# Taking eight unread TensorE products out of an early-fusion transformer block

## The chip, the cores and the metric

One Trainium2 chip, all 8 of its cores, each running the same program on its own eighth of the images. The metric is the device time in microseconds (us) of the slowest core. Engines: PE (TensorE matmul), PEld (its weight load), DVE (VectorE), ACT (ScalarE), POOL (GpSimd), SP (SyncE, which here only issues DMAs).

## The reference

64 images of 96x96x3 are cut into 36 patches of 16x16, each patch is projected from 768 values to 192, and 32 text tokens per image are appended: 68 tokens of 192 per image. One block follows: a linear attention with random features, then a feed-forward net.

```python
h = concat([patches @ W + b, txt], axis=1)            # (64, 68, 192)
# attention on layernorm(h), 12 heads of 16, 64 random features
q, k, v = split_heads(x @ Wq), split_heads(x @ Wk), split_heads(x @ Wv)
qp = exp(q' proj - diag - rowmax) + EPS               # 64 features per head
kp = exp(k' proj - diag - imagemax) + EPS
out = qp (kp^T v) / (qp sum(kp))
h = h + out @ Wo
h = h + gelu(layernorm(h) @ in_weight^T + in_bias) @ out_weight
```

## The kernel before

A core has 8 images, in two groups of 4 (272 tokens each). Every engine has one hand-written instruction list; the order in it is the order of execution, and semaphores (`wait_ge`, `then_inc`) tie the lists together. Group 1's steps are laced between those of group 0. Products whose exactness matters are made in several passes of the faster float type: an operand is split into a high part and a rest (`w0_hi`, `w0_lo`; `w1_hi`, `w1_lo`), and `project_qk` (L840), `values` (L854), `project_o` (L959) and `up` (L982) sum five passes.

The front of TensorE's list: `warm_up` (L795) issues 16 products of a zeroed tile; `embed` (L800) projects the patches, with 12 more zero products between the three parts in which its input arrives; then `transpose_x(0)` turns the normalized tokens, and `project_qk(0, 0..2)` makes queries and keys, followed by `values(0, ...)`. What feeds this part:

- SP issues the DMAs of the weights `w0_raw`, `w1_raw` (L293 to L295). ACT makes `w0_hi`, `w1_hi` (L497) as they land, and then copies the transposed tokens out (`transposed_hi`, L437 and L439).
- DVE normalizes (L589), makes `w0_lo`, `w1_lo` for queries and keys (L704), takes the transposed tokens' rest (L596, L599), and then adds the bias to the third embedded tile (`embedded(2)`, L569) and takes its moments (L575, L582).
- POOL makes the reciprocal deviations (`root`, L330 and L333) and after the fourth of them the rests of the value weights (`split_w`, L384), for which `values(0, 0)` waits.

The second place: `context_of(1, 1, 2)` (L932) is the last contraction of keys and values of group 1. ACT copies its result out (`copy_context(1, 1)`, L476), and `attend(1, 0)` (L940, its products are L946) multiplies the query features with it. `transpose_x2(0)` (products at L825) and `attend(1, 1)` follow, then the feed-forward of group 0: `up` (L1003) and `down` (L1018), laced with the rest of group 1's attention, and after that the feed-forward of group 1.

Between these steps stand calls of `keep_clock(n, bank)` (L849): n products of 128x128 weights with 384 columns of `w0_hi`, each written over the same PSUM bank, which nothing reads before another product starts that bank anew.

Of the kernel before, what the change touches and what calls it, by code (L numbers as in the profile page):

```python
# [13 lines left out]
P = 128  # L14
# [7 lines left out]
DIM, HEADS = 192, 12  # L22
# [76 lines left out]
def build_program(nc, front_x, rest_x, x_second, txt, w_all, proj_t, w1_t, b1, w2, out, out_left):  # L99
    with ExitStack() as ctx:  # L100
        def sb(name, shape, dt=F32):
            return ctx.enter_context(nc.sbuf_tensor(name, shape, dt))
# [9 lines left out]
        w0_hi, w0_lo = sb("w0_hi", [P, 4 * DIM], F32R), sb("w0_lo", [P, 4 * DIM], F32R)  # L112
# [70 lines left out]
        banks = ctx.enter_context(nc.psum_tensor("banks", [P, 8, 512], F32))  # L183
# [248 lines left out]
        def _(act):  # L432
# [66 lines left out]
            def split_ffn(n):  # L499
                _, value, hi, _ = FFN_PARTS[n]  # L500
                for cols in FFN_HALVES:
                    nc.scalar.activation(hi[:, cols], value[:, cols], ACT.Copy).then_inc(ffn_hi, 1)  # L502
# [279 lines left out]
        def _(pe):  # L782
# [46 lines left out]
            def transpose_x(g):  # L829

                def tokens(which):
                    return lambda bank: bank[:, 0:GT].rearrange("p (b s) -> p b s", b=G)[:, :, which]

                transpose_tiles(xt_mm[0][g], *XT_BANKS[g],
                                ((2 * g + 1, slice(0, P), tokens(slice(PATCHES, SEQ)), g + 1),
                                 (2 * g, slice(0, P), tokens(slice(0, MAIN)), tiles_through(1 if g == 0 else 3)),
                                 (LEFT_SLOT, slice(g * QUAD, g * QUAD + G * LEFT), tokens(slice(MAIN, PATCHES)),
                                  tiles_through(2))))
# [7 lines left out]
                    last = nc.tensor.matmul(banks[:, QK_BANKS[g][c], 0:GT], wt, x, start=(n == 0), stop=(n == 4))  # L846
                last.then_inc(qk_mm[g], 1)

            def keep_clock(n, bank):  # L849

                for _ in range(n):
                    nc.tensor.matmul(banks[:, bank, 0:2 * DIM], w0_hi[:, 0:P], w0_hi[:, 0:2 * DIM], start=True, stop=True)

            def values(g, t):  # L854

                x = [xt[g][:, k, KEY_TILES[t]] for k in range(3)]
                at = t % 2 * DIM
                for n, (wt, x) in enumerate(passes(2 * DIM, 3 * DIM, x)):
                    last = nc.tensor.matmul(banks[0:KEY_ROWS[t], V_BANKS[g][t // 2], at:at + DIM], x, wt,  # L859
                                            start=(n == 0), stop=(n == 4))  # L860
                if t > 0:
                    last.then_inc(v_mm[g], 1)
# [163 lines left out]
            for t in range(len(EMBEDDED)):  # L1026
                embed(t)
            pe.wait_ge(w_hi, 1)
            keep_clock(1, 5)
            pe.wait_ge(const_chain, 2)  # L1030
            transpose_x(0)
            keep_clock(4, 5)
            pe.wait_ge(xt_hi[0][0], 2)
            pe.wait_ge(w0_ready, 1)
            pe.wait_ge(w1_ready, 1)
# [102 lines left out]
            queries(1, 5)  # L1138
            context_of(1, 1, 2)

            keep_clock(3, 6)
            pe.wait_ge(qp_exp[1], PAIRS)
            attend(1, 0)
            transpose_x2(0)
# [85 lines left out]
```

## Time and profile before

| | |
|---|---|
| median of 3 runs | 96.83 us (96.73, 96.83, 97.54) |
| the profiled execution, its own time | 96.95 us |
| span of its slowest core (core 6), first to last instruction | 95.2 us |
| spans of the 8 cores | 92.8 to 95.2 us |
| mean granted TensorE clock of the cores | 0.995 to 1.000 of full speed |
| PE busy on core 6 | 87.5 us (92%), 639 records |
| DVE, ACT, POOL busy on core 6 | 52.1, 36.6, 25.1 us |

The span is shorter than the time by what lies around the first and last instruction, 1.75 us here. Busy PE time is an upper bound, as the ends of pipelined matmuls are modelled; start-to-start distances say more. A product of plain float32 operands leaves two matmul records (`attend(1, 0)` has 12 products and 24 records), one of the faster type leaves one.

### The profile page before, as it was taken

How to read it: one execution, taken by the hardware profiler on the slowest of the kernel's cores; microseconds unless marked ns; L12 is line 12 of the kernel's file. 1: busy time of each engine (PE TensorE's matmuls, PEld its weight loads, DVE VectorE, ACT ScalarE, POOL GpSimd, SP SyncE). 2: the span in 40 equal slices, each digit the busy share in tenths (PEclk: the TensorE clock that was granted, in tenths of full speed). 3: DMA queues.
4: the chain of work that ended last, by engine and by line, in shares of the span. 5: the costliest groups of instructions: out<-in, count | busy, mean ns of one | idle time of the engine just before them, and what ended most of it. 6: DMA issues, size and time to landing. Idle time of an engine off the chain costs nothing.

```text
span 95.2 us, 1700 instructions; the slowest of 8 cores (92.8 to 95.2 us)
## 1 busy us (share of the span) xinstructions
PE 87.5 (92%) x639; PEld 73.9 (78%) x639; DVE 52.1 (55%) x129; ACT 36.6 (38%) x95; POOL 25.1 (26%) x68
## 2 busy tenths in 40 slices
PE   4999799759999999989999999998999999999970
PEld 4989578548678847458999999997999979878540
DVE  4497364852598726999678253773544746000040
ACT  2300003683258096043346933629546033732000
POOL 6996333089600058900300030013000040000000
PEclk9999999999999999999999999999999999999999
DMA  1999999933665677200000000000000000200002
GB/s 32 287 193 275 281 248 228 211 103 88 161 162 121 137 170 176 54 0 0 0 0 0 3 7 0 0 0 0 7 0 0 0 0 7 83 0 0 0 5 93
DMA packets 3736, 7.46 MB, mean 78 GB/s; under 512 B 992, under 2 KB 1680, under 8 KB 3728
## 3 DMA queue, kind: packets, MB, share of 16 engines
q1 hardware_dynamic: 3312, 7.12, 30.2%
q10 hardware_dynamic: 416, 0.23, 0.9%
q8 instruction: 5, 0.08, 0.4%
q14 instruction: 3, 0.02, 0.1%
HBM read 4.02 MB, written 0.43 MB: 47 GB/s over the span
## 4 chain that ended last, share of the span: by engine, by line
PE 63%; DMA 11%; DVE 9%; ACT 6%; SPq 5%; issue 2%; POOL 1%; DVEq 0%; ACTq 0%
PE banks L1018 12%; DMA raw<-w_all 11%; PE banks L1003 8%; PE banks L932 7%; PE banks L946 6%; PE banks L875 4%; PE banks L876 3%; PE banks L877 3%; PE banks L859 3%; PE banks L967 3%; DVE nb L650 3%; SPq L294 2%; PE banks L904 2%; PE banks L825 2%; ACT v L453 2%
## 5 line engine op out<-in xcount | busy, mean ns | idle before, releaser
L631 DVE TENSOR_REDUCE bounds<-banks 91x8 f32<-91x512 f32 (+1 forms) x18 | 11.5, 680 | 3.8 <-PE banks L877 3.8
L685 DVE TENSOR_TENSOR h<-banks,h 128x384 f32<-128x384 f32 (+2 forms) x7 | 3.0, 440 | 13.2 <-PE banks L1018 10.8
L932 PE MATMUL banks<-v,kp 91*128 91x68 f32 (+1 forms) x72 | 9.4, 266 | 0.0
L932 PEld LDWEIGHTS banks<-v,kp 91*128 91x128 f32 (+1 forms) x72 | 9.2, 192 | 0.1
L1003 PE MATMUL banks<-qk_hi,up_hi 128*128 128x256 f32 (+1 forms) x36 | 8.9, 320 | 0.0
L330 POOL TENSOR_TENSOR var_eps<-bn_mv,ln_eps 128x1 f32<-128x1 f32 (+2 forms) x6 | 1.4, 234 | 26.6 <-DVE bn_mv L582 26.6
L798 PE MATMUL banks<-qk_lo 128*128 128x256 f32 x40 | 7.2, 345 | 1.3 <-DVE qk_lo L707 1.3
L1018 PE MATMUL banks<-w_sb,front 128*128 128x192 f32 (+1 forms) x36 | 8.0, 350 | 0.0
L469 ACT ACTIVATE qp<-banks 128x272 f32<-128x272 f32 x12 | 4.5, 396 | 8.1 <-PE banks L918 8.1
L798 PEld LDWEIGHTS banks<-qk_lo 128*128 128x128 f32 x40 | 6.6, 245 | 1.3 <-DVE qk_lo L707 1.3
L875 PE MATMUL banks<-proj_hi,qk_hi 128*91 128x512 f32 (+1 forms) x18 | 7.3, 404 | 0.1
L876 PE MATMUL banks<-proj_lo,qk_hi 128*91 128x512 f32 (+1 forms) x18 | 7.1, 393 | 0.0
L877 PE MATMUL banks<-proj_hi,qk_lo 128*91 128x512 f32 (+1 forms) x18 | 7.1, 393 | 0.0
L1018 PEld LDWEIGHTS banks<-w_sb,front 128*128 128x128 f32 (+1 forms) x36 | 4.7, 166 | 3.0 <-issue 2.8
L946 PEld LDWEIGHTS banks<-context,qp 128*68 128x68 f32 x96 | 6.3, 142 | 0.8 <-ACT qp L469 0.7
L497 ACT ACTIVATE w_hi<-raw 128x384 fp32r<-128x384 f32 x4 | 2.0, 518 | 12.7 <-DMA raw<-w_all 12.7
L946 PE MATMUL banks<-context,qp 128*68 128x34 f32 x96 | 6.3, 227 | 0.4 <-ACT context L476 0.4
L401 POOL TENSOR_TENSOR up_lo<-raw,up_hi 128x384 fp32r<-128x384 f32 (+1 forms) x4 | 4.1, 1058 | 9.2 <-ACT up_hi L502 9.2
L464 ACT ACTIVATE kp<-banks 91x768 f32<-91x768 f32 (+1 forms) x6 | 4.8, 808 | 3.7 <-PE banks L910 3.5
L453 ACT ACTIVATE v<-banks,image_of 91x192 f32<-91x192 f32 (+1 forms) x12 | 4.1, 414 | 4.9 <-PE banks L859 2.8
L1003 PEld LDWEIGHTS banks<-qk_hi,up_hi 128*128 128x128 f32 x36 | 5.9, 189 | 0.0
L339 POOL TENSOR_SCALAR kp<-kp 90x768 f32<-90x768 f32 x2 | 1.7, 831 | 14.4 <-ACT kp L464 14.4
(115 smaller groups left out, 189.6 us busy)
## 6 DMA issues: line engine op xcount, KB each, us to landing
stack<-qk_hi SPq DMA_DIRECT2D x16, 102.0 KB, 2.2
front<-front_x SPq DMA_DIRECT2D x3, 320.0 KB, 6.0
stack<-qk_lo SPq DMA_DIRECT2D x8, 102.0 KB, 2.3
w_sb<-w SPq DMA_DIRECT2D x1, 576.0 KB, 9.3
second<-x_second SPq DMA_DIRECT2D x1, 384.0 KB, 10.4
raw<-w_all SPq DMA_DIRECT2D x1, 384.0 KB, 11.5
raw<-w_all SPq DMA_DIRECT2D x2, 192.0 KB, 9.6
raw<-w_t SPq DMA_DIRECT2D x1, 384.0 KB, 7.6
```

Source lines behind the costliest of these rows:

```text
L453: nc.scalar.activation(v_aug[g][t][0:rows, n, :, 0:DH], banks[0:rows, bank, at:at + DIM].rearrange("p (h d) -> p h d", h=HEADS), ACT.Copy, ...
L464: nc.scalar.activation(kp[g][0:rows, t].rearrange("p (a c) -> p a c", a=2), banks[0:rows, first:first + 2, 0:3 * P], ACT.Exp).then_inc(kp_ ...
L469: nc.scalar.activation(qp[g][:, p], banks[:, FOUR[g][p % 2], 0:GT], ACT.Exp).then_inc(qp_exp[g], 1)
L631: nc.vector.tensor_reduce(bounds[g][0:rows, t].rearrange("p (s h) -> p s h", s=2)[:, :, heads], banks[0:rows, dash_bank(g, n)].rearrange(" ...
L798: nc.tensor.matmul(banks[:, 7, 0:2 * P], warm[:, 0:P], warm, start=True, stop=True)
L875: nc.tensor.matmul(out, hi, proj_hi[:], start=True, stop=False)
L876: nc.tensor.matmul(out, hi, proj_lo[:], start=False, stop=False)
L877: nc.tensor.matmul(out, lo, proj_hi[:], start=False, stop=True).then_inc(dash_mm[g], 1)
L932: last = nc.tensor.matmul(banks[:, FOUR[g][2 + n], o:o + images * 2 * VW], kp[g][0:rows, t, p * P:(p + 1) * P], v_aug[g][t][0:rows, :, 2 * ...
L946: last = nc.tensor.matmul(banks[0:SEQ, FOUR[g][n], o:o + 2 * VW], qp[g][:, p, tok(b)], context[g][:, b, p], start=True, stop=True)
L1003: last = nc.tensor.matmul(banks[:, UP_BANKS[g][c % ahead], 0:FFN_TOKENS[g]], wt, x, start=(n == 0), stop=(n == 4))
L1018: last = nc.tensor.matmul(banks[0:rows, bank, at:at + DIM], hid[g][:, c, cols], w2_sb[:, c], start=(c == 0 and at == 0), stop=(c == HC - 1 ...
```

## The change

`keep_clock` and its three calls are removed: one product before `transpose_x(0)`, four between `transpose_x(0)` and `project_qk(0, 0)`, and three between `context_of(1, 1, 2)` and `attend(1, 0)`. All waits stay, and so do the 40 zero products of `warm_up`.

```diff
-            def keep_clock(n, bank):
-
-                for _ in range(n):
-                    nc.tensor.matmul(banks[:, bank, 0:2 * DIM], w0_hi[:, 0:P], w0_hi[:, 0:2 * DIM], start=True, stop=True)
-
...
             pe.wait_ge(w_hi, 1)
-            keep_clock(1, 5)
             pe.wait_ge(const_chain, 2)
             transpose_x(0)
-            keep_clock(4, 5)
             pe.wait_ge(xt_hi[0][0], 2)
...
             context_of(1, 1, 2)
 
-            keep_clock(3, 6)
             pe.wait_ge(qp_exp[1], PAIRS)
             attend(1, 0)
```

## Rows read from the trace of the kernel before

**Rows 1.** The page: busy share, and the span in 40 slices, core 6

```profile
PE 87.5 (92%) x639; PEld 73.9 (78%) x639; DVE 52.1 (55%) x129; ACT 36.6 (38%) x95; POOL 25.1 (26%) x68
...
PEclk9999999999999999999999999999999999999999
```

**Rows 2.** Span and mean granted clock of each core

```profile
core 0: 94.9 us, clock 1.000
...
core 4: 94.3 us, clock 1.000
...
core 6: 95.2 us, clock 1.000
```

**Rows 3.** The chain that ended last, core 6: start, length, what

```profile
16.93 0.55 DVE w_lo L704
...
20.19 0.57 POOL w_lo L384
...
65.44 0.35 ACT context L476
```

**Rows 4.** Timeline of PE, core 6: start, length, operation, [idle before <-releaser]

```profile
15.23 0.44 PE L852 MATMUL banks<-w_hi 128*128 128x384 f32 x1
15.51 0.79 PE L825 MATMUL banks<-ident,xn 128*128 128x128 f32 x6
16.23 0.97 PE L852 MATMUL banks<-w_hi 128*128 128x384 f32 x4
17.62 0.36 PE L846 MATMUL banks<-ot,w_hi 128*128 128x272 f32 x1 [0.42 <-DVE w_lo L704]
...
18.35 0.39 PE L846 MATMUL banks<-ot,w_lo 128*128 128x272 f32 x1 [0.24 <-DVE ot L599]
...
21.41 0.30 PE L859 MATMUL banks<-w_hi,ot 128*91 128x192 f32 x1 [1.15 <-POOL w_lo L384]
```

**Rows 5.** Timelines of DVE and of ACT, core 6, at the front

```profile
15.27 0.37 DVE L589 TENSOR_SCALAR xn<-h,bn_mv,rstd 48x192 f32<-48x192 f32 x1 [0.71 <-POOL rstd L333]
...
16.80 0.38 ACT L437 ACTIVATE ot<-banks 128x272 fp32r<-128x272 f32 x1
```

**Rows 6.** Timeline of PE, core 0, at the same place

```profile
17.52 0.36 PE L846 MATMUL banks<-ot,w_hi 128*128 128x272 f32 x1
...
18.24 0.40 PE L846 MATMUL banks<-ot,w_lo 128*128 128x272 f32 x1 [0.24 <-DVE ot L599]
```

**Rows 7.** Timeline of PE, core 6, around the second place

```profile
64.17 0.78 PE L932 MATMUL banks<-v,kp 90*128 90x68 f32 x6
64.75 0.77 PE L852 MATMUL banks<-w_hi 128*128 128x384 f32 x3
65.93 1.64 PE L946 MATMUL banks<-context,qp 128*68 128x34 f32 x24 [0.41 <-ACT context L476]
```

**Rows 8.** Timeline of PE, core 5, its last matmuls

```profile
88.81 3.10 PE L1018 MATMUL banks<-w_sb,front 128*128 128x192 f32 x14
```

**Rows 9.** Stretches at the end, core 5: PE busy, granted clock, DMA share, GB/s

```profile
93.00:94.00 1.00, 0.00 (x0) 0.84 0.53 197
94.00:95.00 1.00, 0.00 (x0) 0.50 0.00 0
```

**Rows 10.** Timeline of PE, core 6, its last matmuls

```profile
88.81 3.52 PE L1018 MATMUL banks<-w_sb,front 128*128 128x192 f32 x16
```

**Rows 11.** A stretch at the end, core 6, columns as in rows 9

```profile
94.00:95.00 1.00, 0.00 (x0) 1.00 0.13 46
```

**Rows 12.** Timeline of PE at the start, core 6

```profile
1.26 3.76 PE L798 MATMUL banks<-qk_lo 128*128 128x256 f32 x16 [1.26 <-DVE qk_lo L707]
4.84 0.83 PE L810 MATMUL banks<-front 128*128 128x192 f32 x4
5.37 1.72 PE L798 MATMUL banks<-qk_lo 128*128 128x256 f32 x12
```

**Rows 13.** Timeline of PE at the start, core 2

```profile
4.84 1.48 PE L810 MATMUL banks<-front 128*128 128x192 f32 x4
5.87 2.33 PE L798 MATMUL banks<-qk_lo 128*128 128x256 f32 x12
```

## The prediction

> **What bounds the kernel now.** I read the page first: TensorE is busy 92% of the span, and its clock row shows full speed in all 40 slices [rows 1]. So the kernel is bound by matmuls at the full clock, with a few places where TensorE stands for another engine. Next the spans of the cores: the five slowest lie within a microsecond, from 94.3 us on core 4 to 95.2 us on core 6, and the slowest sets the time [rows 2]. A delay on any one of these five can move the result, while a gain has to come on all of them. The profiled execution took 96.95 us with a span of 95.2 us, so 1.75 us lie outside of the span; it stands 0.12 us above the median of 96.83.
>
> Then the chain of work that ended last, at the two places of the change. At the front it runs through DVE's rest of the second weight (16.93 us) and POOL's rests of the value weights (20.19), and not through TensorE; at the second place it runs through ACT's copy of the contexts at 65.44 us [rows 3], and from there on it is TensorE to the end with hardly a gap. The removed products are in neither stretch of the chain. The reader is to see this first: no wait ends on one of them.
>
> **The change, part by part.** It only removes; no wait or DMA is added or moved.
>
> The one product before the transposes starts at 15.23 us, the transposes at 15.51 [rows 4]. Without it they could begin up to 0.28 us earlier. But the last tile that they turn is normalized by DVE until 15.27 + 0.37 = 15.64 us, and ACT reads the turned tokens only at 16.80 [rows 5]. Gain: 0.
>
> The four products run from 16.23 to 17.20 us; the next product starts at 17.62 after 0.42 us of waiting for DVE's `w_lo` [rows 4]. They lie wholly beside that wait. On core 0 the first query product follows at 17.52 without a wait, so there they may hold two passes back; but the third pass waits 0.24 us for DVE again [rows 6], so what is won ends in that wait. After it comes the wait of 1.15 us for POOL's `w_lo`, which ends at 21.41 [rows 4] and which these products don't feed. Gain: 0.
>
> The three products run from 64.75 to 65.52 us, and TensorE waits 0.41 us more, until 65.93, for the contexts [rows 7]. What ACT copies comes from the contraction before them, so they delay nothing. Gain: 0. Sum of the direct effects: 0, bounded by -0.3 us (the 0.28 of the first product, on cores whose weights land early) and 0.
>
> What is left is what the products do for the clock. Without them TensorE's stands grow: at the front from 0.42 to 1.3 us (from 15.51 + 0.79 = 16.30, the end of the transposes, to 17.62), with the stand of 1.15 us shortly behind [rows 4]; at the second place from 0.41 to 1.0 us (from 64.17 + 0.78 = 64.95 to 65.93) [rows 7]. The eight are dense, with 384 columns each. What stands around them is thin: 6 records of transposes at the front [rows 4]; at the second place 24 records of only 34 columns behind the gap [rows 7], after which a few transposes and another such set follow.
>
> Does this clock fall in so short a thinning? The only fall in the trace is after the last matmul. On core 5 the last products end at 88.81 + 3.10 = 91.91 us [rows 8]. The granted clock of the stretch from 93 to 94 us is 0.84, and from 94 on it is 0.50, that is 1.2 GHz [rows 9]. With 1.0 before and 0.5 behind the fall, 0.84 puts it at 93.7 us, 1.8 us after the engine stopped. On core 6 the last products end at 88.81 + 3.52 = 92.33 us [rows 10], and at 95 us, 2.7 us later, the clock is still 1.00 [rows 11]. The lag differs from core to core by more than 0.9 us: on one a stand of under 2 us is enough, on another one of 2.7 us is not. The new stand of 1.3 us with one of 1.15 us close behind comes near to this, and the second place has thin work on the far side of its stand. I reckon a chance of 0.3 to 0.5 for each core and place; no row of before fixes it. If it is 0.4 for each of the five late cores at the second place alone, at least one of them falls with a chance of 1 - 0.6^5 = 0.92. Since the whole mechanism may be absent, I take 0.66 for all falls together (below).
>
> The Trainium skill, TensorE: Matmul & The Clock Gate (Part 4: PE-mode transpose), says that a transpose doesn't count as busy for the clock as other matmuls do. By this the thin work around the removed products is thinner still; it leans to a fall and changes no price, and no row of before can show it.
>
> **The price of a fall.** No fall inside the kernel is in the trace, so I bound it by the start, where the clock is low. Four embedding products and the way to the next line take 5.37 - 4.84 = 0.53 us on core 6 [rows 12] and 5.87 - 4.84 = 1.03 us on core 2 [rows 13], where the clock had not risen yet: a factor of 1.9, the two levels of 2.4 and 1.2 GHz. So dense work loses half of the time that it spends at the low level. On core 6 that level lasted from 1.26 to about 4.84 us, 3.6 us [rows 12]; on core 2 until some point in the products that end at 5.87 + 2.33 = 8.20, up to 7 us [rows 13]. One fall thus costs 3.6 / 2 = 1.8 us, up to 7 / 2 = 3.5 us, if TensorE is the bound all through it. Behind the second place it is; less some of the stands that the low stretch swallows (the 0.4 to 1.0 us before the outputs), that is 1.2 to 1.8 us, and I take 1.5, nearest to core 6's length. At the front part of the slowness goes into the wait of 1.15 us: 0.3 to 1.8 us.
>
> The same page (Part 1) says of the rise at a kernel's start that its penalty is under 1% of a typical span. By that, as an estimate, one low stretch would cost at most 0.95 us here and the time would be 97.9 us at most; the rows of the start say more.
>
> **Forecast.** One or more of the late cores fall once, mostly at the second place. The slowest span is then that of a core that had 94.5 to 95.2 us, plus 1.5 us: 96.0 to 96.7, and with 1.75 us outside of it 97.8 to 98.4. As the slowest of several that may fall, it lies in the upper part: 98.3 us. With the price from 1.2 to 1.8 and some cost at the front, the forecast's own range is 97.8 to 99.0.
>
> **Rivals.**
> - No core falls. Then the longest stand inside the kernel goes from 1.15 to 1.3 us only, and that is too short. For it: full speed in every slice before, with that stand in it [rows 1, 4], and the lag of over 2.7 us on core 6 [rows 10, 11]. Against it: core 5's 1.8 us [rows 8, 9]. Time: 96.8 us, the median plus 0 (96.5 to 97.1, with the bound of the direct effects). Chance 0.29.
> - The clock falls at both places on one core, or stays low for longer, as on core 2 at the start [rows 13], because the low stretch itself has a stand of about 1 us in it. Price 1.5 + 1.3 us or more on a core of about 95 us: 95 + 2.8 + 1.75 = 99.6 us (99.0 to 100.5). Chance 0.15.
> - Faster: the products are in TensorE's way. From start to next start the first takes 0.28 us, the four about 0.8 us and the three about 0.6 us. If all of that came off the path on every late core, it would be 96.95 - 1.7 = 95.3 us. The point from which it decides is the wait behind each group, which has to be gone; on core 6 the waits of 0.42 and 0.41 us are there [rows 4, 7], and only core 0's front has none [rows 6]. Chance 0.05.
>
> **How the numbers follow.** Forecast 0.51, no fall 0.29, two falls or a long one 0.15, faster 0.05. About 1%, 0.97 us, is what a measurement of this kernel can tell from no change. Slower by more: 0.51 + 0.15, less 0.02 for a fall on an early core that stays hidden: 0.64. Within 1%: 0.29 + 0.02 = 0.31. Faster: 0.05. The range goes from the no-fall case (96.6) to the lower part of the two-fall case (99.6); it leaves out the faster case, the lower edge of the no-fall case and the longest falls, under 0.2 together. As the range spans cases of two kinds, the likeliest one's own range of 97.8 to 99.0 is the one that the forecast stands on.
>
> **What the profile after would show.** Right: at both places the chain keeps its course; on core 6 TensorE's idle time before the queries' first product grows to about 1.3 us and before the attention outputs to 1.0 us; a granted clock of 0.50 appears for a few microseconds behind about 18 or 66 us, on some cores and not on others, and in it the products of `up` have about 0.21 us from start to start instead of half of that; the span of such a core is 1.2 to 1.8 us longer. Wrong: full clock to the last matmul on all cores, with spans as before (the first rival); a fall whose cost a later stand hides (then the price is mis-sized); attention outputs that start clearly before 65.9 us on the late cores (the third rival).

## The result and the profile after

| | before | after |
|---|---|---|
| median | 96.93 us (4 runs, 96.73 to 97.54) | 101.01 us (4 runs, 100.24 to 101.94) |
| ratio | | 1.035, 95% interval 1.026 to 1.044 |
| profiled execution, span of its slowest core | 96.95 us, 95.2 us | 100.61 us, 98.9 us |

Slower by 3.5 to 4.2%. The forecast was 98.3 us with a range up to 99.6: the way was right, the size was not. (The ratio leaves out executions in which one die ran over 1% longer than the other at a lower clock, two of the four here, which the falls described below can bring about by themselves; the median takes all.)

The page of the changed kernel, core 1: busy share, and the clock in 40 slices of the span. It answers to [rows 1].

```profile
PE 90.9 (92%) x631; PEld 78.1 (79%) x631; DVE 51.7 (52%) x129; ACT 36.9 (37%) x95; POOL 25.1 (25%) x68
...
PEclk9999999999999999999999999965557999999999
```

TensorE has 8 records fewer and is busy for over 3 us more, on another core. The clock row holds the answer: five slices in which it isn't full, from about 65 us on. The cores of the same execution, span and mean granted clock, answer to [rows 2]:

```profile
core 0: 97.4 us, clock 0.945
core 1: 98.9 us, clock 0.948
core 2: 96.0 us, clock 0.964
...
core 6: 96.6 us, clock 0.965
core 7: 98.6 us, clock 0.931
```

In this execution every core has lost clock. Two levels stand out: 0.964 with spans of about 96 us, and 0.948 with up to 98.9. Cores 0 and 7 lie below their level because they also lost clock at the front. Core 1 in stretches of 2 us (the column behind POOL is the granted clock):

```profile
64.00:66.00 2.00, 1.02 (x10) 0.91 (x9) 0.88 (x3) 1.93 (x5) 0.51 (x1) 0.79 0.00 0
66.00:68.00 2.00, 2.00 (x21) 2.00 (x20) 0.00 (x0) 0.64 (x2) 0.00 (x0) 0.50 0.04 8
68.00:70.00 2.00, 2.00 (x17) 1.93 (x16) 1.49 (x4) 0.65 (x2) 0.00 (x0) 0.50 0.00 0
70.00:72.00 2.00, 2.00 (x18) 2.00 (x18) 0.41 (x2) 0.00 (x0) 0.00 (x0) 0.50 0.00 0
72.00:74.00 2.00, 2.00 (x12) 2.00 (x12) 0.65 (x2) 0.47 (x1) 0.00 (x0) 0.50 0.00 0
74.00:76.00 2.00, 2.00 (x16) 2.00 (x15) 0.88 (x5) 1.52 (x8) 0.00 (x0) 0.65 0.00 0
76.00:78.00 2.00, 2.00 (x19) 2.00 (x18) 0.26 (x2) 0.84 (x2) 0.00 (x0) 1.00 0.00 0
```

The shares of 0.79 and 0.65 place the fall at 2 x 0.42 = 0.84 us before 66 and the rise at 1.4 us behind 74: TensorE runs at 1.2 GHz from 65.2 to 75.4 us, for 10.2 us. What that does to the work is seen in the timeline of TensorE on this core: the two sets of attention outputs (L941), the first product of `up` (L998) and the first of `project_o(1)` (L962).

```profile
65.28 2.90 PE L941 MATMUL banks<-context,qp 128*68 128x34 f32 x24 [0.98 <-ACT context L476]
68.00 1.09 PE L825 MATMUL banks<-ident,xn 128*128 128x128 f32 x4
68.88 2.87 PE L941 MATMUL banks<-context,qp 128*68 128x34 f32 x24
71.56 0.56 PE L998 MATMUL banks<-qk_hi,up_hi 128*128 128x256 f32 x1
...
76.93 0.25 PE L962 MATMUL banks<-w_hi,ot 128*128 128x192 f32 x1
```

The same core in the kernel before (five lines higher in the code):

```profile
64.92 1.64 PE L946 MATMUL banks<-context,qp 128*68 128x34 f32 x24 [0.41 <-ACT context L476]
...
68.30 0.37 PE L1003 MATMUL banks<-qk_hi,up_hi 128*128 128x256 f32 x1
...
72.00 0.33 PE L967 MATMUL banks<-w_hi,ot 128*128 128x192 f32 x1
```

The outputs start after a stand of 0.98 us (1.0 was forecast) at nearly the same time. From there to `project_o(1)` it was 72.00 - 64.92 = 7.08 us; now it is 76.93 - 65.28 = 11.65. So 4.57 us of this core's 4.9 us longer span arise here, and the 0.36 us by which the outputs start later come from the front: the queries' first product starts at 17.00 us on this core and started at 16.65 before. Small products and transposes slow down by about as much as the large ones: the first set of 24 records takes 2.90 us instead of 1.64, the four transposes 1.09 instead of 0.63, and the first ten products of `up` take 2.28 us from start to start instead of 1.28.

At the front the clock fell on two of the eight cores as well. Core 0, PE timeline, and its clock in stretches:

```profile
17.30 0.37 PE L846 MATMUL banks<-ot,w_hi 128*128 128x272 f32 x1 [1.26 <-DVE w_lo L704]
...
21.09 0.44 PE L854 MATMUL banks<-w_hi,ot 128*91 128x192 f32 x1
```

```profile
18.00:20.00 2.00, 1.98 (x10) 1.98 (x11) 1.00 (x4) 0.70 (x3) 0.87 (x3) 0.59 0.70 176
20.00:22.00 2.00, 1.99 (x12) 1.70 (x12) 1.40 (x4) 1.36 (x4) 2.00 (x10) 0.56 0.16 59
```

Here the clock was low for (0.41 + 0.44) x 2 x 2 = 3.4 us, and the stand before the value products, 1.15 us in [rows 4], is gone: the slower query and key products have filled it. From the queries' first product to the first product with the random projection (L870, L875 before) it is 5.48 us on this core and was 5.16 before, so most of the loss is swallowed.

### The profile page after: what moved, and what is told of

Read it like the earlier page. It is cut to its first block, busy times and chain, and to the rows that moved or that the text cites. A ratio compares the mean times of both kernels' runs of the same rounds, so it can differ in the third digit from the quotient of the medians.

```text
span 98.9 us, 1684 instructions; the slowest of 8 cores (96.0 to 98.9 us)
## 1 busy us (share of the span) xinstructions
PE 90.9 (92%) x631; PEld 78.1 (79%) x631; DVE 51.7 (52%) x129; ACT 36.9 (37%) x95; POOL 25.1 (25%) x68
## 4 chain that ended last, share of the span: by engine, by line
PE 65%; DMA 11%; DVE 8%; ACT 5%; SPq 3%; issue 2%; POOL 1%; DVEq 0%; ACTq 0%
PE banks L1013 12%; DMA raw<-w_all 11%; PE banks L998 9%; PE banks L941 9%; PE banks L927 7%; PE banks L870 3%; PE banks L871 3%; PE banks L872 3%; PE banks L854 3%; PE banks L962 3%; DVE nb L650 2%; PE banks L825 2%; PE banks L899 2%; ACT v L453 2%; PE banks L846 2%
## 5 line engine op out<-in xcount | busy, mean ns | idle before, releaser
L998 PE MATMUL banks<-qk_hi,up_hi 128*128 128x256 f32 (+1 forms) x36 | 9.8, 349 | 0.0
L941 PEld LDWEIGHTS banks<-context,qp 128*68 128x68 f32 x96 | 8.9, 187 | 1.2 <-ACT qp L469 1.1
L941 PE MATMUL banks<-context,qp 128*68 128x34 f32 x96 | 8.9, 266 | 1.0 <-ACT context L476 1.0
L798 PE MATMUL banks<-qk_lo 128*128 128x256 f32 x40 | 7.8, 364 | 1.3 <-DVE qk_lo L707 1.3
L798 PEld LDWEIGHTS banks<-qk_lo 128*128 128x128 f32 x40 | 7.2, 264 | 1.3 <-DVE qk_lo L707 1.3
L870 PE MATMUL banks<-proj_hi,qk_hi 128*91 128x512 f32 (+1 forms) x18 | 7.3, 405 | 0.1
L998 PEld LDWEIGHTS banks<-qk_hi,up_hi 128*128 128x128 f32 x36 | 6.8, 218 | 0.0
L490 ACT ACTIVATE qp<-banks,b_sb 128x256 f32<-128x256 f32 x6 | 2.8, 473 | 8.3 <-PE banks L998 8.3
```

The costliest lines, as they stand in the source:

```text
L798: nc.tensor.matmul(banks[:, 7, 0:2 * P], warm[:, 0:P], warm, start=True, stop=True)
L870: nc.tensor.matmul(out, hi, proj_hi[:], start=True, stop=False)
L941: last = nc.tensor.matmul(banks[0:SEQ, FOUR[g][n], o:o + 2 * VW], qp[g][:, p, tok(b)], context[g][:, b, p], start=True, stop=True)
L998: last = nc.tensor.matmul(banks[:, UP_BANKS[g][c % ahead], 0:FFN_TOKENS[g]], wt, x, start=(n == 0), stop=(n == 4))
```

## The experiments

"Low" means a core whose mean clock over its span is under 0.99; all executions of a kernel are counted, 8 cores each. A mean of 0.98 stands for about 3.4 us at the low level in all, 0.965 for about 6.8, 0.948 for about 10.2, as the stretches of the profiles show (0.5 x 10.2 / 98.9 = 0.052). The kernel before had 1 low core of 288 in the 36 executions beside these runs: its mean was 0.965, its span 97.9 us, and its execution took 99.61 us where the others took 96.35 to 97.72. So three products make a fall rare and don't rule it out.

| kernel | median, us | beside it, before | ratio (95%) | low cores |
|---|---|---|---|---|
| changed kernel | 101.01 | 96.93 | 1.035 (1.026 to 1.044) | 26 of 32 |
| e1: front's five out | 97.21 | 96.85 | 1.003 (0.999 to 1.007) | 18 of 80 |
| e2: second place's three out | 101.23 | 96.85 | 1.045 (1.040 to 1.050) | 29 of 32 |
| e3: one at the second place | 101.08 | 96.85 | none | 19 of 40 |
| e4: two at the second place | 96.66 | 96.85 | 0.998 (0.995 to 1.001) | 0 of 80 |
| e5: eight behind the outputs' start | 101.23 | 97.14 | 1.039 (1.033 to 1.044) | 37 of 48 |
| e6: three ahead of the contraction | 100.21 | 97.14 | none | 5 of 32 |
| e7: four at the front, two at the second | 97.28 | 97.14 | 1.002 (0.999 to 1.004) | 1 of 96 |

**e1.** Only the front's products are taken out.

```diff
-            keep_clock(1, 5)
...
-            keep_clock(4, 5)
```

> The five products at the front are out, the three at the second place stay. Theory 1 (the loss is the low clock behind the second place; a fall at the front is swallowed by the stand for POOL's weight rests): within 0.5 us of the kernel before, 96.8 to 97.4 us, even where one or two cores fall to 1.2 GHz near 18 us; no core is low near 66 us. Rival A (the loss follows the number of products taken out, five of eight): 2 us slower, about 99 us. Rival B (a fall at the front is what makes the later one, or costs as much): 98 us or more.

Measured: no difference that the ratio can tell; in the profiled execution no core is low near 66 us, two are near 19. Core 1, one of them:

```profile
18.00:20.00 2.00, 1.76 (x12) 1.76 (x12) 1.09 (x4) 1.20 (x5) 0.65 (x2) 0.81 0.71 181
20.00:22.00 2.00, 1.46 (x8) 1.17 (x7) 1.78 (x4) 1.04 (x4) 2.00 (x10) 0.50 0.10 41
22.00:24.00 2.00, 2.00 (x17) 1.78 (x16) 0.00 (x0) 0.45 (x2) 1.81 (x12) 0.84 0.63 152
```

Rivals A and B fall. But the front isn't free: the 62 cores at full clock have a mean span of 93.98 us, the 15 with a mean clock near 0.98 have 95.14, and the 3 near 0.965 have 96.33. The 1.2 us between the first two are not all the price of a fall. Here are the queries' first product and the first one with the random projection, on core 1, whose clock fell, and then on core 2, whose clock didn't:

```profile
17.52 0.36 PE L846 MATMUL banks<-ot,w_hi 128*128 128x272 f32 x1 [1.41 <-DVE w_lo L704]
...
23.29 0.40 PE L875 MATMUL banks<-proj_hi,qk_hi 128*91 128x512 f32 x1
```

```profile
16.71 0.37 PE L846 MATMUL banks<-ot,w_hi 128*128 128x272 f32 x1 [1.36 <-DVE w_lo L704]
...
21.86 0.39 PE L875 MATMUL banks<-proj_hi,qk_hi 128*91 128x512 f32 x1
```

The way between them takes 5.77 us on core 1 and 5.15 on core 2, so the fall costs 0.6 us; the other 0.8 us of core 1's 1.4 us longer span is there before, as its queries start later. Core 0, the other one whose clock fell, shows the same 0.6 us and a start 0.4 us later. The loss seldom shows, since it strikes none to three of eight cores and lifts them to where the slowest core is anyway. It is there all the same: the ten executions reach up to 98.78 us, where the 19 of the kernel before beside them don't exceed 97.38, and their mean is 97.36 us against 96.83. So "swallowed" in my expectation was too strong.

**e2.** Only the second place's three are taken out.

```diff
-            keep_clock(3, 6)
```

> Only the three products ahead of the attention outputs are out. Theory 1: all of the loss, 100.0 to 101.5 us, with most cores at 1.2 GHz from about 65 us on for 7 to 10 us and none near 18 us. Rival A (by the count, three of eight): about 98.5 us. Rival B (front): within 0.5 us of before.

Measured: the whole loss, 101.23 us (theory 1 had 100.0 to 101.5). 29 of 32 cores are low. One of the four executions took 104.22 us, with core means down to 0.886, longer at the low level than any traced stretch; why is open. The other three took 100.85 to 101.34 us, with 21 of 24 cores low. In the profiled execution only core 3 is not:

```profile
core 3: 94.7 us, clock 1.000
core 4: 96.4 us, clock 0.965
core 5: 99.6 us, clock 0.949
```

**e3.** One product instead of three.

```diff
-            keep_clock(3, 6)
+            keep_clock(1, 6)
```

> One product instead of three ahead of the attention outputs, the front as before. Theory 1, if the fall hangs on how little TensorE does around that stand: some cores fall and some don't, so the slowest core still shows most of the loss: 99 to 101 us, and the cores of one run that stay at full clock have spans as before (93 to 95 us), those that fall are 3 to 5 us longer. Rival C (the products matter by what they do to the order or the timing of other work, not by the clock): all cores alike, the loss scaled to about two thirds, 99.5 us, whatever a core's clock.

Measured: 101.08 us, just above the 99 to 101 of theory 1, and half of the cores are low. This is the run that shows the clock as the cause, since all three kinds of core are in one execution. TensorE on core 0, then core 3, then core 5, from the first outputs to the first product of `project_o(1)`:

```profile
65.36 1.64 PE L946 MATMUL banks<-context,qp 128*68 128x34 f32 x24 [0.76 <-ACT context L476]
...
72.44 0.33 PE L967 MATMUL banks<-w_hi,ot 128*128 128x192 f32 x1
```

```profile
65.16 1.98 PE L946 MATMUL banks<-context,qp 128*68 128x34 f32 x24 [0.76 <-ACT context L476]
...
75.30 0.27 PE L967 MATMUL banks<-w_hi,ot 128*128 128x192 f32 x1
```

```profile
64.84 2.90 PE L946 MATMUL banks<-context,qp 128*68 128x34 f32 x24 [0.76 <-ACT context L476]
...
76.53 0.25 PE L967 MATMUL banks<-w_hi,ot 128*128 128x192 f32 x1
```

Their mean clocks and spans, in the same execution:

```profile
core 0: 94.6 us, clock 1.000
...
core 3: 97.3 us, clock 0.963
...
core 5: 98.5 us, clock 0.948
```

The stand ahead of the outputs is 0.76 us on all three. The way from the outputs to the projection takes 7.08 us on core 0, as long as before; 10.14 us on core 3; 11.69 us on core 5. So a fall costs 3.1 us if the low level lasts 6.8, and 4.6 us if it lasts 10.2, and a core without a fall loses nothing. Rival C wanted all cores alike. Over the five executions the 21 cores at full clock have a mean span of 93.95 us, the 8 with a clock near 0.965 have 97.42, the 11 near 0.948 have 99.0: 3.5 and 5.0 us more.

**e4.** Two products instead of three.

```diff
-            keep_clock(3, 6)
+            keep_clock(2, 6)
```

> Two products instead of three ahead of the attention outputs. Theory 1: falls on fewer cores than with one product; if none falls 96.8 us, if any of the late ones does 99 us or more; nothing in between for a core by itself. Rival C: about a third of the loss on all cores, 98 us.

Measured: 96.66 us, no core low in 80. The stand is then 0.58 us, as the timeline of core 7 shows:

```profile
64.81 0.60 PE L852 MATMUL banks<-w_hi 128*128 128x384 f32 x2
65.99 1.64 PE L946 MATMUL banks<-context,qp 128*68 128x34 f32 x24 [0.58 <-ACT context L476]
```

Theory 1 had "fewer" falls; it is none. One product more or less, 0.16 us of work, moves the share of low cores from 0 to about a half. Rival C (98 us) falls.

**e5.** None ahead of the outputs, eight inside the stretch that had run low.

```diff
-            keep_clock(3, 6)
             pe.wait_ge(qp_exp[1], PAIRS)
             attend(1, 0)
+            keep_clock(4, 6)
             transpose_x2(0)
+            keep_clock(4, 0)
             attend(1, 1)
```

> No product ahead of the attention outputs; instead four dense ones behind the first set of them and four behind the second group of transposes, inside the stretch that ran at 1.2 GHz. They add 8 x 0.32 = 2.6 us of work at the low level. Theory 1a (the low level lasts 7 to 10 us because the work in it, outputs of 34 columns and transposes, is thin, and ends soon after dense work begins): the clock still falls near 65 to 67 us on most cores, but comes back sooner: no core is low for 10.2 us, many for 3.4 us, and the time is 99 to 100.5 us in spite of the added work. Rival D (the length is a fixed property of a fall in the middle of a kernel, 7 to 10 us whatever runs in it): the same lengths as in the changed kernel and a time of 102.5 to 104 us.

Measured: 101.23 us, above the 99 to 100.5 of theory 1a and below the 102.5 to 104 of rival D. On the lengths the two are told apart. 37 of 48 cores still fall, but 20 of them have a mean clock near 0.98 and 17 near 0.965, and none is lower, where e2, with the same stand ahead of the outputs, had none near 0.98 and 16 of 32 below 0.955. Core 1, TensorE, and its clock:

```profile
65.47 1.89 PE L946 MATMUL banks<-context,qp 128*68 128x34 f32 x24 [0.98 <-ACT context L476]
67.17 1.63 PE L852 MATMUL banks<-w_hi 128*128 128x384 f32 x4
...
69.30 1.31 PE L852 MATMUL banks<-w_hi 128*128 128x384 f32 x4
70.45 1.61 PE L946 MATMUL banks<-context,qp 128*68 128x34 f32 x24
```

```profile
66.00:68.00 2.00, 2.00 (x21) 2.00 (x21) 0.56 (x2) 0.83 (x2) 0.00 (x0) 0.67 0.04 8
68.00:70.00 2.00, 2.00 (x9) 1.83 (x8) 0.40 (x2) 0.52 (x2) 0.00 (x0) 0.50 0.00 0
70.00:72.00 2.00, 2.00 (x28) 1.97 (x28) 0.73 (x2) 0.12 (x1) 0.00 (x0) 0.98 0.00 0
```

The second set of outputs takes 1.61 us again: the clock came back by 70.1 us, 3.4 us after its fall. So the length of the low stretch hangs on what runs in it; rival D falls. The products cost what they save: the 11 cores that didn't fall have a mean span of 96.16 us, 1.7 us more than the full-clock cores of the kernel before beside them (94.49).

The length also hangs on when the fall comes. With the moments of fall and rise worked out from the clock's shares as on core 1 of the changed kernel, the profiled executions of the changed kernel, e2, e3 and e6 hold 21 falls at this place. The ten that come no later than 0.81 us behind the outputs' start last 10.2 us, the eleven that come 0.96 to 2.31 us behind it last 6.8. In e5's execution the one early fall (0.07 us) lasts 6.8 us and the five late ones (1.2 to 2.1 us) last 3.4.

**e6.** The three stand ahead of the last contraction.

```diff
+            keep_clock(3, 6)
             context_of(1, 1, 2)
 
-            keep_clock(3, 6)
```

> The three products stand ahead of the last contraction of keys and values, not between it and the attention outputs: TensorE's stand of 1.0 us is as in the changed kernel, but the dense work is close in front of it. Theory 1 (what TensorE does in the whole stretch decides): no core falls near 65 us; the products are now on the chain and cost 3 x 0.16 = 0.5 us, 97.3 us. Rival E (the stand of 1.0 us by itself brings the clock down): falls on most cores and 100 to 102 us.

Measured: three of four executions at 100.06 to 100.80 us, with one or two low cores each; the fourth, with none, at 97.70, 0.56 us above the kernel before, as the price of three products on the chain. So 5 of 32 cores fall where I expected none, against 29 of 32 in e2 with nearly the same stand (0.89 us on all eight cores here, 0.98 in e2). Rival E, that the stand by itself brings the clock down, would have made most of them fall. Theory 1 holds in part only: dense work in front of the stand protects, but less surely than in it. Core 0 of the profiled execution:

```profile
64.78 0.69 PE L852 MATMUL banks<-w_hi 128*128 128x384 f32 x3
65.31 0.78 PE L932 MATMUL banks<-v,kp 90*128 90x68 f32 x6
66.98 1.70 PE L946 MATMUL banks<-context,qp 128*68 128x34 f32 x24 [0.89 <-ACT context L476]
...
69.38 2.87 PE L946 MATMUL banks<-context,qp 128*68 128x34 f32 x24
```

```profile
68.00:70.00 2.00, 2.00 (x21) 1.93 (x20) 1.03 (x3) 0.93 (x4) 0.00 (x0) 0.60 0.03 8
```

The first set still runs at the full clock and the second doesn't. The share of 0.60 places the fall at 68.4 us, behind the stand and in the middle of the thin work.

**e7.** The first product and one of the three are out.

```diff
-            keep_clock(1, 5)
...
-            keep_clock(3, 6)
+            keep_clock(2, 6)
```

> The product ahead of the first transposes is out, the four behind them stay, and two of the three stay at the second place: the version with the fewest products for which no fall is expected. Theory 1: no core low before the end, 96.6 to 96.9 us, not to be told from the kernel before. If the first product matters to the clock: a core or two low near 18 us, still within 0.5 us.

Measured: 97.28 us, ratio 1.002 (0.999 to 1.004), one core low of 96, at 0.982. The time is above the 96.6 to 96.9 expected, but so is that of the kernel before beside it, 97.14. Two of the eight products can go at no cost. Neither e4 nor e7 is faster than the kernel before, which agrees with a direct cost of nothing. So do the cores that kept full clock with more products gone: their mean spans are 93.98 us in e1 and 93.95 in e3, against 94.14 in the kernel before beside them, within the 0.3 us that the forecast allowed.

## Why the prediction was right in its direction and wrong in its size

- **No wait ends on the products; direct effects sum to 0.** Right. The stand before the outputs grew to 0.98 us with the outputs starting where they did. On core 0 the queries' first product waits 1.26 us now, where it had not waited before [rows 6]. e4 and e7, which take one and two products out with no fall or one, show no gain, and the full-clock cores of e1 and e3 gain 0.2 us at most, where the third rival wanted 1.7: it is out.
- **The clock falls behind the second place, on some cores.** Right in place, too low in number there. I took 0.3 to 0.5 for each core and place; e2 has 29 of 32 at the second place, while e1 has 18 of 80 low cores with the front's products out, less than I took. The evidence that I used, the lag after the last matmul [rows 8 to 11], only says that a short stand can be enough; it can't give a chance for another kind of thinning.
- **The price of a fall, 1.5 us.** This is the step that failed. Half of the low stretch was about the right rule: 3.1 us of 6.8 and 4.6 of 10.2 on the cores of e3, because TensorE is the bound and has no stands left there. For the same reason nothing had to be taken off for a swallowed stand, and the subtraction was wrong besides: 1.8 less 0.4 to 1.0 is 0.8 to 1.4 us, not 1.2 to 1.8. The length was mis-sized. I took 3.6 us from the start of core 6 [rows 12], where the low stretch is filled with dense products, and put the up to 7 us of core 2 [rows 13] in a rival with a chance of 0.15. At the second place the stretch is filled with outputs of 34 columns and transposes, and it lasted 6.8 or 10.2 us: on core 1 `up` starts at 71.56 us, and the clock is back at 75.4. The sum with the measured term: a core of 94 us plus 4.6, plus the 1.7 us outside of the span, is 100.3; the profiled execution took 100.61.
- **The low level at the start.** The length of 3.6 us was read from the distances of products alone. The granted clock reads 1.00 there, as on core 2 in rows 13's stretch:

```profile
4.00:6.00 2.00, 2.00 (x10) 2.00 (x9) 1.48 (x1) 0.00 (x0) 2.00 (x3) 1.00 0.85 133
```

The doubled distances speak for the low level, but the clock row of [rows 1] and the means of [rows 2] don't hold it, and it was no measured length of a fall.

- **The front.** 0.3 to 1.8 us for a fall were forecast; on the two traced cores of e1 it costs 0.6 us, mostly hidden since few cores fall.
- **Rivals.** "No core falls" is out for the changed kernel. The second rival, a longer low stretch of 99.0 to 100.5 us, was the nearest, though the median of 101.01 us lies beyond it too. Its mechanism of a longer low stretch is right; its reason for that, a stand within the low stretch, is not: on core 1 the low stretch from 65.2 us on has no stand after the 0.1 us before the outputs, and it lasted 10.2 us.
- **The Trainium skill.** Its statement that a transpose doesn't count as busy for the clock (TensorE: Matmul & The Clock Gate, Part 4: PE-mode transpose) leaned the right way, but no run here separates transposes from the small products beside them. The estimate from Part 1 of the same page of the Trainium skill, under 1% of the span for a low stretch at a kernel's start, doesn't carry over to the middle: one low stretch cost 3.1 to 4.6 us there, 3 to 5% of the span. The measurement decides.

What stays open: which part of the thin work (the 34-column products, the transposes or the stand) weighs how much, what sets the moment of the fall, which decides between 6.8 and 10.2 us (e5), and the rare falls that remain: one core of 288 in the kernel before, one of 96 in e7.

## What to carry to other kernels

Work that nothing reads can still be worth its place: before taking it out, look not only at the waits, but at how thin TensorE's work around it is, and how thin the work would be in which the clock has to come back. Price a clock fall by half of the low stretch, and take the length of that stretch from what would run in it, not from a dense warm-up. With eight cores the slowest one decides, so a fall that strikes half of the cores costs as much as one that strikes nearly all (e3 and e2: 101.08 and 101.23 us).

## What the runs showed of the hardware

- The step is steep: with two products (0.58 us of stand) 0 of 80 cores fell in e4 and 1 of 96 in e7 (at which place wasn't traced), with one (0.76 us) 19 of 40, with none (0.98 us) 29 of 32.
- A low stretch in the middle of the kernel lasted 6.8 or 10.2 us in thin work, the longer one on the ten traced cores where it began no later than 0.81 us behind the outputs' start. Once eight dense products stood in it, 20 of the 37 falling cores had a mean clock that stands for 3.4 us (e5).
- At 1.2 GHz the outputs of 34 columns slow down about as much as large products: 24 records in 2.90 us instead of 1.64, ten products of 256 columns in 2.28 us instead of 1.28.
